# Loads by need, residual rows loaded in place, and reordered queues in a transformer layer on eight cores

**Profiler page.** One profiled execution on the slowest core, in us unless ns is written; L12 is line 12 of the kernel. 1 busy time (PEld: TensorE's weight loads), 2 busy tenths in 40 slices (PEclk: granted clock), 3 DMA queues, 4 the chain that ended last, 5 costly groups with the idle time before them and its releaser, 6 DMA issues.

```text
span 1507.7 us, 18669 instructions; the slowest of 8 cores (1499.1 to 1507.7 us)
## 1 busy us (share of the span) xinstructions
PE 1411.1 (94%) x7092; PEld 662.7 (44%) x7092; DVE 552.0 (37%) x992; ACT 416.4 (28%) x705; POOL 186.6 (12%) x98
## 2 busy tenths in 40 slices
PE   0799999989887999999999999999999999999997
PEld 0344444445343444444444445444444444444333
DVE  0655465334642111121121466562222222224456
ACT  0333444330466211212212344541111111111224
POOL 0232211212348100000010112110000000000000
PEclk9999999999989999999999999999999999999999
DMA  9502111062523831221120111231002100100112
GB/s 180 186 1 59 54 54 31 1 100 82 140 84 70 146 70 35 43 49 36 29 84 1 28 55 44 98 140 56 1 3 110 56 1 1 56 1 1 56 57 112
DMA packets 15927, 90.97 MB, mean 60 GB/s; under 512 B 2016, under 2 KB 2144, under 8 KB 12896
## 3 DMA queue, kind: packets, MB, share of 16 engines
q1 hardware_dynamic: 13824, 62.53, 12.0%
q0 software_dynamic: 2016, 27.26, 10.2%
HBM read 108.66 MB, written 8.39 MB: 78 GB/s over the span
## 4 chain that ended last, share of the span: by engine, by line
PE 85%; DVE 5%; DMA 4%; issue 3%; ACT 2%; POOL 1%; DVEq 0%; SPq 0%; ACTq 0%; POOLq 0%
PE P L777 25%; PE P L968 18%; PE P L755 15%; PE P L345 10%; PE P L381 5%; PE P L882 3%; DMA xsA<-xkv 2%; PE P L557 2%; PE P L693 1%; PE P L935 1%; DMA xsC<-xkv 1%; PE P L316 1%; DVE ln L207 1%; DVE ln L232 1%; DVE ln L208 1%
## 5 line engine op out<-in xcount | busy, mean ns | idle before, releaser
L777 PE MATMUL P<-S,GB 128*128 128x512 bf16 x1776 | 389.5, 379 | 0.0
L968 PE MATMUL P<-T,S 128*128 128x512 bf16 x1408 | 310.0, 382 | 7.1 <-ACT sl L978 7.1
L784 DVE TENSOR_TENSOR R<-R,P 128x1024 f32<-128x1024 f32 x111 | 135.5, 1220 | 392.3 <-PE P L777 392.2
L777 PEld LDWEIGHTS P<-S,GB 128*128 128x128 bf16 x1776 | 173.8, 98 | 209.2
L755 PE MATMUL P<-T,S 128*128 128x512 bf16 x1024 | 227.0, 381 | 4.3 <-ACT GB L760 4.3
L968 PEld LDWEIGHTS P<-T,S 128*128 128x128 bf16 x1408 | 138.1, 98 | 177.0 <-issue 14.6
L345 PE MATMUL P<-S,HT 128*128 128x512 bf16 x768 | 174.3, 382 | 0.0
L760 ACT ACTIVATE GB<-P,pv 128x512 bf16<-128x512 f32 x128 | 86.9, 687 | 257.9 <-PE P L755 257.9
L755 PEld LDWEIGHTS P<-T,S 128*128 128x128 bf16 x1024 | 100.2, 98 | 125.9 <-issue 6.9
L978 ACT ACTIVATE sl<-P 128x512 bf16<-128x512 f32 x88 | 52.2, 596 | 356.4 <-PE P L968 356.4
L981 DVE SCALAR_TENSOR_TENSOR GB<-sl,P 128x512 bf16<-128x512 bf16 x88 | 60.4, 688 | 222.3 <-PE P L968 206.4
(11 more groups left out here) (103 smaller groups left out, 954.9 us busy)
## 6 DMA issues: line engine op xcount, KB each, us to landing
S<-wff POOLq DMA_DIRECT2D x8, 2048.0 KB, 16.0
xsA<-xkv SPq DMA_DIRECT2D x16, 512.0 KB, 15.4
xsB<-xkv SPq DMA_DIRECT2D x16, 512.0 KB, 3.7
xsC<-xkv SPq DMA_DIRECT2D x16, 512.0 KB, 5.7
xsD<-xkv SPq DMA_DIRECT2D x16, 512.0 KB, 3.7
y<-R SPq DMA_DIRECT2D x15, 512.0 KB, 2.6
S<-wgT SPq DMA_DIRECT2D x3, 2048.0 KB, 8.1
S<-wuT SPq DMA_DIRECT2D x3, 2048.0 KB, 8.2
```

The lines of the kernel that those rows point to most:

```text
L777: tk = p.pe(lambda e, hc=hc, hf=hf: e.matmul(P[pr][:, hf * 512:(hf + 1) * 512], gb[:, hc * 512 + tile * 128:hc * 512 + tile * 128 + 128], ...
L784: t_R[i] = p.ve(lambda e: e.tensor_tensor(rrow(i), rrow(i), P[pr][:, :], ALU.add), tk, t_R[i])
L968: tk = p.pe(lambda e, c=c, hc=hc, b=b, sw=sw: e.matmul(bank(b), S[sw][:, c * 1024 + hc * 128:c * 1024 + hc * 128 + 128], T[:, c * 2048 + t ...
```

**Old kernel.**

| what | value |
|---|---|
| profiled execution, device time | 1510.44 us |
| its span on the slowest core | 1507.7 us (cores 1499.1 to 1507.7) |
| TensorE busy | 1411.1 us, 94%, 7092 matmuls |
| VectorE, ScalarE, GpSimd busy | 552.0, 416.4, 186.6 us |
| mean granted TensorE clock, all cores | 0.988 to 0.991 of full speed |
| x tile 0, x tile 1 used first at | 21.84, 35.77 us |
| first projection matmul | 50.06 us |
| granted clock 410 to 430 us, 430 to 490 us | 0.74, 0.91 |
| TensorE idle 410 to 490 us | 17.6 us |
| TensorE idle 1300 to 1480 us | 7.1 us |

**Reference program.**

```python
# x: (4, 4096, 1024) f32, 4 heads of 256; a core owns 2048 rows of one batch
h = layer_norm(x, ln1_g, ln1_b)
q, k, v = h @ wq, h @ wk, h @ wv                 # split in heads
q = softmax(q * 256**-.25, axis=-1)              # over a head's 256
k = softmax(k * 256**-.25, axis=-2)              # over all 4096 rows
context = einsum('bhnd,bhne->bhde', k, v)
x1 = x + einsum('bhnd,bhde->bhne', q, context) @ wo + bo
h = layer_norm(x1, ln2_g, ln2_b)
x2 = x1 + gelu(h @ w_ff1 + b_ff1) @ w_ff2 + b_ff2   # 1024 -> 4096 -> 1024
x3 = _layernorm(x + x2 @ w_d + b_d)
hidden = silu(x3 @ w_gate.T) * (x3 @ w_up.T)        # 1024 -> 3072
return _layernorm(x3 + hidden @ w_down.T)
```

**Modification.**

- The loads at the start come in another order. wk comes in four pieces, and pieces and x tiles wait for earlier pieces or tiles. wq is loaded from tile 8 on.
- The first eight tiles are transposed one by one (`T_tile`), and the first four are projected in column halves (`K_half`).
- The column sums of `acc` are taken once, and the reciprocals on the partitions come from VectorE.
- The residual x is loaded straight into the sixteen rows of R and gets its bias there; the slots `xsC` are gone. The residual and LayerNorm (`attn_ln`) are queued behind the transposes and their copies.
- `Q_tr` is queued later in several places, and `FF1` of block 0 uses six banks.
- In the last network the normalization and store of a tile are queued one `hc` after its rstd.

```diff
-    t_pv = p.dma("sync", "pv", pv[:, :], pv_d[:, 0:66])
-    t_one = p.dma("sync", "ones", ones[:, :], pv_d[:, 66:194])
-    t_cb = p.dma("sync", "cb", cb[:, :], cb_d[:, :])
...
+    def T_tile(j):
+
+        u, t4 = j // 4, j % 4
+        ht = HT[u % 2]
+        for hb in range(2):
+            b = tbank()
+            pb = bank(b).bitcast(BF16)
+            for k in range(4):
+                c = 4 * hb + k
+                tk = p.pe(lambda e, c=c, k=k, pb=pb: e.transpose(
+                    pb[:, k * 128:(k + 1) * 128], xh(j)[:, c * 128:(c + 1) * 128], ident),
+                    *([t_xn[j], free[b], t_cb] if k == 0 else []), sig=(k == 3))
+            for k in range(4):
+                c = 4 * hb + k
+                src = pb[:, k * 128:(k + 1) * 128]
+                dst = ht[:, c * 512 + t4 * 128:c * 512 + t4 * 128 + 128]
+                if hb == 0:
+                    t = p.se(lambda e, src=src, dst=dst, c=c: e.activation(
+                        dst, src, AF.Identity, bias=pcol(B1, c), scale=pcol(G1, c)), tk, t_pv)
+                else:
+                    t = p.ve(lambda e, src=src, dst=dst, c=c: e.tensor_scalar(
+                        dst, src, pcol(G1, c), pcol(B1, c), ALU.mult, ALU.add), tk, t_pv)
+                t_ht[j][c // 2] = t
+            free[b] = t
...
+    def K_half(i, hf):
+
+        b = (2 * i + hf) % 6
+        ht = HT[0]
+        for c in range(8):
+            tk = p.pe(lambda e, c=c: e.matmul(
+                bank(b), ht[:, c * 512 + i * 128:c * 512 + i * 128 + 128], wk_ap(c, hf),
+                start=(c == 0), stop=(c == 7)),
+                t_ht[i][c // 2], t_wk[2 * hf + c // 4], free[b], sig=(c == 7))
+        t_htfree[0] = tk
+        t_E[i] = p.se(lambda e: e.activation(er(i)[:, hf * 512:(hf + 1) * 512], bank(b),
+                                             AF.Exp, scale=0.25), tk)
+        free[b] = t_E[i]
...
     load_x(0)
-    half = lambda hf: (S[0][:, hf * 4096:(hf + 1) * 4096], wk_d[:, hf * 4096:(hf + 1) * 4096])
-    t_wk = [p.dma("gpsimd", "wk%d" % hf, *half(hf)) for hf in range(2)]
-    for j in range(1, 8):
-        load_x(j)
-    t_wq = load_w("gpsimd", 1, wq_d, 0)
-    for j in (16, 17):
-        load_x(j)
-    A1(0)
-    for j in range(5):
-        A1(j + 1)
+    t_pv = p.dma("sync", "pv", pv[:, :], pv_d[:, 0:66])
+    t_cb = p.dma("sync", "cb", cb[:, :], cb_d[:, :])
+    load_x(1)
+    t_wk = []
+    for k in range(4):
+        t_wk.append(p.dma("gpsimd", "wk%d" % k, S[0][:, k * 2048:(k + 1) * 2048],
+                          wk_d[:, k * 2048:(k + 1) * 2048], t_wk[k - 2] if k >= 2 else None))
+    for j, after in ((2, t_wk[0]), (3, t_wk[0]), (4, t_wk[2]), (5, t_wk[2]),
+                     (6, t_wk[3]), (7, t_x[4])):
+        load_x(j, after)
+    t_one = p.dma("sync", "ones", ones[:, :], pv_d[:, 66:194])
+    p.se(lambda e: e.activation(ln[:, 191:192], pcol(CEPS, 0), AF.Ln), t_pv)
+    for j in range(4):
+        A1(j)
         A2(j)
-    for f in range(4):
-        T_fill(0, f)
-
-    for i in range(24):
+        T_tile(j)
+        if j >= 1:
+            K_half(j - 1, 0)
+    A1(4)
+    K_half(3, 0)
+    A1(5)
+    A2(4)
+    for i in range(4):
+        K_half(i, 1)
+        acc_add(i)
+        if i >= 2:
+            T_tile(i + 2)
+        A(i)
+    for i in range(4, 28):
         g, c, u = i // 8, i % 8, i // 4
         own = i >= 16
         last = i % 4 == 3
+        if i == 8:
+            t_wq = load_w("gpsimd", 1, wq_d, 0, t_x[15])
+        if last and g == 0:
+            T_fill(u + 1, 0)
+            T_fill(u + 1, 1)
         K(i, 0 if own else i % 2)
-        if i >= 17:
+        if i < 6:
+            T_tile(i + 2)
+        if own and i > 16 and not last:
             Q_tr(i - 1)
...
-        if i > 28:
-            Q_tr(i - 1)
-        if i == 30:
+        if i > 29:
+            Q_tr(i - 2)
+        if i == 29:
...
-    bS = tbank()
-    for m in range(8):
-        ts = p.pe(lambda e, m=m: e.matmul(
-            bank(bS)[:, m:m + 1], acc[:, m * 128:(m + 1) * 128], ones[:, 0:1],
-            start=True, stop=True), free[bS] if m == 0 else None, sig=(m == 7))
-    t_iv = p.ve(lambda e: e.reciprocal(iv[:, 0:8], bank(bS)[:, 0:8]), ts)
-    free[bS] = t_iv
-    t_bo = p.dma("sync", "bi", BI[:, :], bias_d[0:128, :], ts)
+        if i == 29:
+            t_Sbc = p.se(lambda e: e.activation(Sbc[:, :], P[2][:, :], AF.Identity), ts)
+            free[4] = free[5] = t_Sbc
+
+            t = p.ve(lambda e: e.tensor_tensor(
+                acc[:, :].rearrange("p (m n) -> p m n", m=8),
+                Sbc[:, :].rearrange("p (m n) -> p m n", m=8),
+                ident.unsqueeze(1).to_broadcast([128, 8, 128]), ALU.mult), t_Sbc)
+            t = p.ve(lambda e: e.tensor_reduce(
+                iv[:, 8:16], acc[:, :].rearrange("p (m n) -> p m n", m=8), AX.X, ALU.add), t)
+            t_iv = p.ve(lambda e: e.reciprocal(iv[:, 0:8], iv[:, 8:16]), t)
+            t_bo = p.dma("sync", "bi", BI[:, :], bias_d[0:128, :], t)
...
+    rrow = lambda i: R[:, i * 1024:(i + 1) * 1024]
+
+    def load_xc(i, *toks):
+        t_xc[i] = p.dma("sync", "xc%d" % i, rrow(i), x_d[(16 + i) * 128:(17 + i) * 128, :], *toks)
 
     def add_bo(i):
-        t_xb[i] = p.gp(lambda e: e.tensor_tensor(xc(i), xc(i), BI[:, :], ALU.add),
+        t_xb[i] = p.gp(lambda e: e.tensor_tensor(rrow(i), rrow(i), BI[:, :], ALU.add),
                        t_xc[i], t_bo)
 
+
     for i in range(4):
-        load_xc(i)
+        load_xc(i, t_g[2][7], t_acc[0])
...
+    for i in range(4, 16):
+        load_xc(i, t_g3[0], t_acc[0])
...
-    t_f1[0] = load_w("gpsimd", 2, f1_d, 0, t_cw[0])
-
-
-    rrow = lambda i: R[:, i * 1024:(i + 1) * 1024]
+    for i in range(4, 10):
+        add_bo(i)
+    t_f1[0] = load_w("gpsimd", 2, f1_d, 0, t_cw[0], t_xc[15])
+    for i in range(10, 16):
+        add_bo(i)
...
-        tr = p.ve(lambda e: e.tensor_tensor(rrow(i), P[pr][:, :], xc(i), ALU.add),
-                  tk, t_xb[i], t_g3[0])
+
+    def attn_ln(i):
+        pr, tk = t_opr[i], t_o[i]
+        tr = p.ve(lambda e: e.tensor_tensor(rrow(i), P[pr][:, :], rrow(i), ALU.add),
+                  tk, t_xb[i])
...
-    FF1(0, range(0, 3), [4, 5])
+    arot = [2, 3, 4, 5, 0, 1]
+    done = FF1_mm(0, range(0, 3), arot)
     T2_fill(3, 0)
     T2_fill(3, 1)
-    FF1(0, range(3, 6), [4, 5])
+    FF1_act(done)
+    FF1(0, range(3, 5), arot)
     T2_fill(3, 2)
     T2_fill(3, 3)
-    FF1(0, range(6, 8), [4, 5])
+    FF1(0, range(5, 8), arot)
...
             if hc < len(between):
-                between[hc]()
+                newton[hc] = rstd_dve(*between[hc][1:])
+            if 1 <= hc <= len(between):
+                norm_out(between[hc - 1][0], *newton[hc - 1])
```

More of the change, by code:

```diff
@@ L161, in build_nc @@
     CT = at("CT", 2048, BF16, oXA)
-    xsC = at("xsC", 4096, F32, oG)
     xh2 = at("xh2", 8192, BF16, oS0)
@@ L254, in xs, with load_x @@
         return xsB[:, (j % 2) * 1024:(j % 2 + 1) * 1024]
-    def load_x(j):
+    def load_x(j, after=None):
         slot = "xa%d" % (j % 8) if j < 16 else "xb%d" % (j % 2)
@@ L262, in load_x @@
             prev = t_xn[j - 2]
-        t_x[j] = p.dma("sync", slot, xs(j), x_d[j * 128:(j + 1) * 128, :], prev)
+        t_x[j] = p.dma("sync", slot, xs(j), x_d[j * 128:(j + 1) * 128, :], prev, after)
     t_ln = [None] * 32
@@ L284, in A2 @@
             load_x(j + 8)
+        elif 8 <= j < 10:
+            load_x(j + 8)
         elif 16 <= j < 30:
@@ L300, in tbank @@
         return b
-    t_ht = [[None] * 4 for _ in range(8)]
+    t_ht = [[None] * 4 for _ in range(32)]
     t_htfree = [None, None]
@@ L330, in T_fill, with proj @@
                     tk, t_htfree[u % 2], t_pv)
-        t_ht[u][f] = t
+        for j in range(4 * u, 4 * u + 4):
+            t_ht[j][f] = t
         free[b] = t
-    def proj(i, pr, w, wt, halves):
+    def T_tile(j):
[21 more added lines that the diff above has]
+            free[b] = t
+    def proj(i, pr, w, wt):
         u, t = i // 4, i % 4
         ht = HT[u % 2]
[L338 to L341, removed]
+        for n, (c, hf) in enumerate((c, hf) for c in range(8) for hf in range(2)):
+            ws = [t_ht[i][c // 2]]
             if n == 0:
                 ws += [free[2 * pr], free[2 * pr + 1]]
-            ws += [wt[hf]] if c == 0 else []
+            ws += wt if n == 0 else []
             tk = p.pe(lambda e, c=c, hf=hf: e.matmul(
@@ L359, in K @@
     def K(i, pr):
-        tk = proj(i, pr, wk_ap, t_wk, i < 4)
+        tk = proj(i, pr, wk_ap, t_wk)
         g2 = t_g[i // 8 - 2][7] if i >= 16 else None
@@ L364, in K, with acc_add @@
         free[2 * pr] = free[2 * pr + 1] = t_E[i]
+        acc_add(i)
+    def acc_add(i):
         if i == 0:
@@ L405, in Q_mm @@
     def Q_mm(i, pr):
-        return proj(i, pr, wx_ap(1), [t_wq, t_wq], False)
+        return proj(i, pr, wx_ap(1), [t_wq])
     def Q_soft(i, pr, tk, middle):
@@ L448, in build_nc @@
     load_x(0)
-    half = lambda hf: (S[0][:, hf * 4096:(hf + 1) * 4096], wk_d[:, hf * 4096:(hf + 1) * 4096])
```

(97 more changed lines are left out.)

**Forecast.** TensorE, busy 1411 of 1508 us, was taken as the bound, with about 97 us idle to win from. Gains of 30 + 16 + 5 + 3 = 54 us gave 1455 us, range 1443 to 1473.

**Effect.** The edit saved 3.7% of the run time.

The changed kernel takes 1453.45 us (median) against 1509.42 us: ratio 0.9626, 95% interval 0.961 to 0.9643. The profiled execution took 1453.23 us, with a span of 1451.7 us on its slowest core. Times in this document leave out runs in which one die ran at a visibly lower clock, but for this median of 1453.45 us, which counts one such run (without it 1453.23 us; the ratio leaves it out too).

The account below looks back on a forecast made before the run.

Parts of the forecast that it names:

- gains in series on TensorE add: Whole kernel: the gains lie in stages that follow each other on TensorE, so they sum to 54 us.
- Start: Up to the K projection of tile 8: loads in order of need move it from 87.17 to near 57, 30 us less.
- few short waits for tiles: First eight projections: besides 28 us of matmuls and some 6 us of transposes, only a few short waits for tiles.
- Attention output: First attention matmul to second FFN product, 116.6 us: sixteen rows of R end waits for slot reloads, 16 us less.
- Slow clock as part of the loss: Attention output: matmuls take 401 instead of 379 ns because TensorE pauses and its granted clock falls.
- Tail: Waits on sl, 7.1 us, where a normalization waiting for VectorE holds the ScalarE queue: 5 us less.
- Column sums and q transposes: The changes to the column sums and the q transposes together give 3 us.

**Why the prediction was right in the time and wrong in its shares.**

The forecast was 1455 us (1443 to 1473), and the kernel took 1453.45 us against 1509.42. The main cause is that TensorE, which sets the pace for nearly the whole span, lost idle time and time at a low granted clock in four stretches that follow each other: 25.0 us in the attention output, 17.0 at the start, 11.6 in the last network, 9.7 between the q projections and the attention; 7.3 us were given back in the stage between. The sum of the forecast, 30 + 16 + 5 + 3 = 54, met the measured 56.0 because its errors cancel, and that is luck: the start gave 13 us less than forecast, the attention output 9 and the last network 6.6 us more.

**That gains in series on TensorE add: right.** With the old start alone put back the changed kernel took 1469.8 us, 16.3 more, close to the 17.0 us of the start's stretch. With the later normalization and store of the last network alone, the kernel before took 1498.6 us, 10.9 less.

**Start, 30 us forecast, 17.0 measured: mis-sized.** That the gated loads let TensorE begin long before all of wk, wq and eight x tiles have landed is right: x tile 1 was used at 16.35 instead of 35.77 us. The Trainium skill says in "DMA: Bandwidth & Descriptors", section "Issuing engines are not separate DMA queues", that transfers interleave on the same 16 engines whichever engine started them. The trace agrees: x tile 0, queued on another engine than wk, was used at 21.84 us when all was queued at once, and at 5.86 us now. Two terms were too small. The first projection began at 20.6, not 15 us: the identity for the transposes landed at 12.4 and x tile 1 at 16.35 us. From there to tile 8 the forecast had 42 us (28 of matmuls, 6 of transposes, the rest short waits), and it took 49.4. Its "few short waits for tiles" left out that the first four tiles pass one by one through VectorE, ScalarE and TensorE, because the statistics of a tile are queued on VectorE behind the copies of the tile before: 6.0 us per tile for what is 2.2 us of TensorE work at full clock, and the granted clock was 0.83 from 20 to 40 us and 0.91 from 40 to 60 us. With only that order turned round the tiles came every 4.3 us, tile 8 was projected at 64.9 instead of 70.0 us, and the kernel took 1448.8 us, 4.6 less.

**Attention output, 16 us forecast, 25.0 measured: the step that failed is the cause.** The prediction took the reloads of the four residual slots, behind GpSimd's 39.2 us of idle time, as the main thing that holds TensorE, and left a part of the 13.3 us of waits for ScalarE's transposed copies standing. The slots do hold it, but the larger cause is the order of ScalarE's queue. With the slots alone put back the kernel took 1460.2 us, 6.7 more; with LayerNorm alone queued ahead of the transposes and their copies again it took 1469.6 us, 16.2 more. In that order ScalarE normalizes the newest tile, which it can do only after TensorE and VectorE are through with it, before it empties the two banks of transposes. TensorE meanwhile has finished the next tile and waits, 9.9 us in six waits. That 9.9 us of waits cost 16.2 us fits the granted clock, 0.83 and 0.91 over 60 us around them. The two causes act at the same place: the longest wait was 6.1 us before, 2.7 with the queue order alone and 3.8 with the slots alone. The 13.3 us of waits before are 0.2 us now. The forecast also left out that the first FFN product waited 4.3 us for ScalarE's gelu in this stretch; this wait is gone in every kernel with six banks for that product, and was not tried alone.

**Slow clock as part of the loss: right, but without a figure of its own in the forecast.** The attention's 256 matmuls average 379 instead of 401 ns, and TensorE is busy with them for 56.4 instead of 61.2 us. The Trainium skill, "TensorE: Matmul & The Clock Gate", section "Wait — 56ns, not 53.3ns?", gives 215.7 ns from start to start of such matmuls at 2.4 GHz and 426.7 at 1.2 GHz. The trace agrees with both. 16 matmuls take 3.45 us on the chain, 215.6 ns each. In the first projections, between 20.6 and 36.2 us, a weight load, one for each matmul, begins every 0.43 us while they run. After the start's pauses 16 matmuls took 5.30 us: their weight loads begin every 0.43 us from 50.2 to 53.2 us, the lower level, and faster before and after.

**Tail, 5 us forecast, 11.6 measured: mis-sized.** The mechanism is right: the head of ScalarE's queue was a normalization that waited for VectorE's chain of small steps, and behind it stood the activation that empties a bank of the gate product. The forecast took a part of TensorE's 7.1 us of waits for it. In fact all went, with 4.3 us of slow clock behind them: two blocks of gate, up and second product took 47.16 us each before, and 41.44 us now. The later store alone brought 10.9 us in the kernel before.

**Column sums and q transposes, 3 us forecast, 9.7 - 7.3 = 2.4 measured: right only in the sum.** From the q projection of tile 28 to the attention 9.7 us went: two q transposes had waited 1.6 and 0.9 us, the small f32 products for the column sums with the wait for their ScalarE copy held TensorE from 333.1 to 337.5 us, the matmuls after it were slow (16 of them took 5.24 us instead of 3.45), and 1.1 us were a later wait for VectorE. These parts were not tried one by one. The 7.3 us that came in the stage before, the K and q projections of the core's own tiles, were not foreseen at all. At every fourth tile of a core's own the last transposes were moved behind the G pass. VectorE copies them ahead of the q softmax in its queue, so the softmax starts when the G pass is over, and the next q transposes wait 2.5 us for it, three times, twice with slow clock behind it on the slowest core. With those transposes back ahead of the G pass the kernel took 1445.6 us, 7.8 less.

**What stays open.** The four parts put back or tried alone make 16.3 + 6.7 + 16.2 + 10.9 = 50.1 us, and the column sums with the q transposes 2.4. The remaining 3.5 of 56.0 us were not told apart; the 4.3 us wait for gelu, which went with the six banks of the first FFN block, is the likeliest part. The old slots and the old queue order were not put back together, so how far their 6.7 and 16.2 us overlap is open. Whether earlier loads of x tile 1 and the identity would bring the start closer to 15 us was not tried.

**What to carry to other kernels.**

Look for the in-order queue before looking for the transfer: idle time of GpSimd on a load was 39.2 us and the slots behind it were worth 6.7 us, while the order that put a LayerNorm ahead of the copies TensorE waited for was worth 16.2. Queue what the bottleneck engine needs next ahead of anything whose own input comes later. This held four times here: bank-emptying copies and LayerNorm (16.2 us), the gate's activation and the normalization (10.9 us), the next tile's statistics and this tile's copies (4.6 us, not in the change), and the q softmax and the last transposes' copies (7.8 us, where the change went the wrong way). Price recurring waits of TensorE at about one and a half times their length: here 9.9 us of waits cost 16.2 us, 4.3 us cost 6.7, and 7.1 us cost 10.9.

**What the runs showed of the hardware that had not been expected.**

Waits of TensorE of 2.5 to 2.7 us were followed by a lower granted clock in most places, but not in all. With LayerNorm queued ahead of the transposes' copies there were three waits of 2.7 us, some 21 us apart, each with one of 0.3 to 0.7 us right behind it, and in the three stretches of 20 us around them the clock was 0.83, 0.91 and 0.91 of full speed. In the middle stage of the changed kernel the slowest core had three waits of 2.5 us: after the one that ended at 179.7 us the clock was 0.85 over the next 10 us, after the one at 228.9 it stayed at 1.00, and after the one at 276.6 it was 0.90 from 280 to 290 us. Cores 0, 1 and 6 of the same run had the same three waits and a clock of 1.00 around all of them, while on the other five it was 0.91 from 170 to 190 us. So a wait's price differs from place to place and from core to core; those three cores have spans of 1445.9 to 1446.6 us, the others 1449.8 to 1451.7, and the start differs between the cores as well.

The granted clock of a stretch does not tell everything. From 40 to 60 us of the kernel before it is 1.00, and yet the weight loads of the first projections begin every 0.43 us from 50.5 to 53.9 us and only then every 0.21 us.
